# Two grouped attention scores at a time, each in one half of the array's rows

### What is the reference?

```
q = q.reshape(b, l, KVH, GROUPS, HD).transpose(0, 2, 3, 1, 4)
k = k.reshape(b, s, KVH, HD).transpose(0, 2, 1, 3)
v = v.reshape(b, s, KVH, HD).transpose(0, 2, 1, 3)
scores = jnp.einsum('bkgld,bksd->bkgls', q, k) * scale
scores = scores + encoder_attention_mask[:, :, None, :, :]
attn = jax.nn.softmax(scores, axis=-1)
out = jnp.einsum('bkgls,bksd->bkgld', attn, v)
out = out.transpose(0, 3, 1, 2, 4).reshape(b, l, H)
out = out @ Wo + bo
x = out + hidden_state
```

### Which lines change?

The queries of two heads of a group (g even and g odd) go to rows 0 to 47 and 64 to 111, and the keys of each key head to both halves. A score is a matmul over 48 rows, at row 0 or row 64 of the array, and two scores are issued one after the other, at the end of every odd head, for heads H + 3 and H + 4. The zero rows and their two memsets are gone. Loads of stacks are 6 for every 8 heads instead of 4, and keys are loaded twice. In the wide stage `load_context(2)` and `load_wk(1)` are moved behind `share_appended`, one wait for eight replaces eight waits before the additions of `bo`, and a weight split is spread over two places.

```diff
@@ -71,8 +71,8 @@
 
 
 
-    q_dram = nc.dram_tensor("gqa_queries", [LAYERS, B, 3, P, 4, L], F32, kind="Internal").ap()
-    k_dram = nc.dram_tensor("gqa_keys", [STEPS0, 3, P, KEYS], F32, kind="Internal").ap()
+    q_dram = nc.dram_tensor("gqa_queries", [LAYERS, B, 2, 3, KVH, 16, 2, L], F32, kind="Internal").ap()
+    k_dram = nc.dram_tensor("gqa_keys", [STEPS0, 3, 16, KVH, KEYS], F32, kind="Internal").ap()
     sems = []
     with ExitStack() as ctx:
         def sb(name, shape, dt=F32):
@@ -102,8 +102,8 @@
         k_h, k_l = (sb(n, [P, KEYS], F32R) for n in ("k_h", "k_l"))
 
 
-        q_s = sb("q_s", [P, 4, 2, 4, L], F32R)
-        k_s = sb("k_s", [P, 4, KEYS], F32R)
+        q_s = sb("q_s", [P, KVH, 2, L], F32R)
+        k_s = sb("k_s", [P, KVH, KEYS], F32R)
         v_raw = sb("v_raw", [KT, 3, P])
 
 
@@ -289,14 +289,14 @@
                 sp.wait_ge(q_lo, u + 1)
                 high, low = query_parts(u)
                 for part, src in enumerate((high, high, low)):
-                    sp.dma_start(q_dram[i, 4 * quad:4 * quad + 4, part, :, g, :].rearrange("b p l -> p b l"),
+                    sp.dma_start(q_dram[i, 4 * quad:4 * quad + 4, g % 2, part, :, :, g // 2, :].rearrange("b kv d l -> (kv d) b l"),
                                  src.rearrange("p (b l) -> p b l", b=4).bitcast(F32))\
                       .then_inc(q_stored[u % 2], 16)
 
             def store_keys(n):
                 sp.wait_ge(k_lo, n + 1)
                 for part, src in enumerate((k_h, k_l, k_h)):
-                    sp.dma_start(k_dram[n, part], src[:].bitcast(F32)).then_inc(k_stored, 16)
+                    sp.dma_start(k_dram[n, part].rearrange("d kv k -> kv d k"), src[:].bitcast(F32)).then_inc(k_stored, 16)
 
             def load_stacks(n, t):
 
@@ -305,14 +305,14 @@
                     sp.wait_ge(q_stored[u], 96 * (n // 4 + 1))
                 if n >= 1:
                     sp.wait_ge(s_ready, NH * (n - 1) + 8 * t + 8)
-                else:
-                    sp.wait_ge(cleared, 2)
                 for side in range(2):
-                    rows, heads = slice(64 * side, 64 * side + 48), slice(32 * t + 16 * side, 32 * t + 16 * side + 16)
-                    sp.dma_start(q_s[rows, t, side].rearrange("r g l -> r (g l)").bitcast(F32),
-                                 q_dram[n // B, n % B, :, heads].rearrange("x d g l -> x d (g l)"))\
+                    rows, kvs = slice(64 * side, 64 * side + 48), slice(2 * t, 2 * t + 2)
+                    for kv in range(2 * t, 2 * t + 2):
+                        sp.dma_start(q_s[rows, kv].rearrange("r g l -> r (g l)").bitcast(F32),
+                                     q_dram[n // B, n % B, side, :, kv].rearrange("x d g l -> x d (g l)"))\
+                          .then_inc(qk_landed[t], 16)
+                    sp.dma_start(k_s[rows, kvs].bitcast(F32), k_dram[n, :, :, kvs].rearrange("x d kv k -> (x d) kv k"))\
                       .then_inc(qk_landed[t], 16)
-                    sp.dma_start(k_s[rows, t, :].bitcast(F32), k_dram[n, :, heads]).then_inc(qk_landed[t], 16)
 
             load_rows(0)
             sp.dma_start(X[:, 0:4], a["x"][0:4].rearrange("b l d -> l b d")).then_inc(x_landed[0], 16)
@@ -409,7 +409,7 @@
                 if n >= 1:
                     pool.wait_ge(o_ready, KVH * (n - 1) + 4 * half + 4)
                 else:
-                    pool.wait_ge(cleared, 3)
+                    pool.wait_ge(cleared, 1)
                 heads = slice(4 * half, 4 * half + 4)
                 raw = v_raw[:].rearrange("k t (h d) -> k t h d", d=16)[:, :, heads]
                 for t in range(3):
@@ -690,11 +690,12 @@
                     return
                 n, kv, g = H // NH, H % NH // 4, H % 4
                 if H % 8 == 0:
-                    pe.wait_ge(qk_landed[kv // 2], 64 * (n + 1))
+                    pe.wait_ge(qk_landed[kv // 2], 96 * (n + 1))
                 if H >= 2:
                     pe.wait_ge(max_ready, H - 1)
-                pe.matmul(Sb[H % 2][0:L, 0:KEYS], q_s[:, kv // 2, kv % 2, g, :], k_s[:, kv // 2, :], start=True, stop=True)\
-                  .then_inc(s_ready, 1)
+                rows = slice(64 * (g % 2), 64 * (g % 2) + 48)
+                pe.matmul(Sb[H % 2][0:L, 0:KEYS], q_s[rows, kv, g // 2, :], k_s[rows, kv, :], start=True, stop=True,
+                          tile_position=(64 * (g % 2), 0)).then_inc(s_ready, 1)
 
             def turn(H):
                 pe.wait_ge(exp_done, H + 1)
@@ -844,16 +845,18 @@
             pe.wait_ge(q_lo, 4)
             for part in range(9):
                 values(0, part)
-            for H in range(3):
+            for H in range(4):
                 score(H)
             for n in range(STEPS0):
                 for s in range(NH):
                     H = NH * n + s
                     turn(H)
-                    score(H + 3)
                     if H >= 5 and H % 4:
                         weigh(H // 4 - 1, H % 4 - 1)
                     fill(n, s)
+                    if s % 2:
+                        score(H + 3)
+                        score(H + 4)
             for c in range(3):
                 weigh(QUADS0 - 1, c)
             spread_inv(STEPS0 - 1, 1)
@@ -1036,8 +1039,6 @@
                         norm(n - 1)
 
             vec.memset(ctx_raw[:, :, S:KEYS], 0.0).then_inc(pad_cleared, 1)
-            vec.memset(q_s[:].bitcast(F32), 0.0).then_inc(cleared, 1)
-            vec.memset(k_s[:].bitcast(F32), 0.0).then_inc(cleared, 1)
             vec.memset(v_s[:].bitcast(F32), 0.0).then_inc(cleared, 1)
             for t in range(3):
                 row_statistics(0, t)
@@ -1934,10 +1935,10 @@
                         load_wx(12 * i + 3, "q", i, 3)
                     elif u == 21:
                         load_wx(wv_split(i, 0), "v", i, 0)
-                    elif u == 28 and i == 0:
-                        load_wk(1)
-                        load_context(2)
                 share_appended(LAYER * i)
+                if i == 0:
+                    load_context(2)
+                    load_wk(1)
 
             load_norm(0)
             load_wx(0, "q", 0, 0)
@@ -2019,8 +2020,8 @@
                 if i == 0:
                     split_context(0)
                 pool.wait_ge(bo_landed, 16 * (i + 1))
+                pool.wait_ge(h_made, B * i + B)
                 for b in range(B):
-                    pool.wait_ge(h_made, B * i + b + 1)
                     pool.tensor_tensor(X[:, b, :], X[:, b, :], bo[:], ALU.add).then_inc(bo_added, 1)
 
             for i in range(2):
@@ -2139,8 +2140,8 @@
                     act.wait_ge(vec_made, 2)
                 for u in range(QUERY_USES):
                     query(i, u)
-                    if u == 1:
-                        for c in range(DC):
+                    if u < 2:
+                        for c in range(2 * u, 2 * u + 2):
                             split_wx(12 * i + 1, wo_h, c, SCALE)
                     elif 4 <= u < 8:
                         turned_row(i, u)
@@ -2541,10 +2542,11 @@
                 statistics(i, 1)
                 for u in range(QUERY_USES):
                     query(i, u)
-                    if u == 1:
-                        row(i, 4)
-                        for c in range(DC):
+                    if u < 2:
+                        for c in range(2 * u, 2 * u + 2):
                             split_wx(12 * i + 1, wo_h, wo_l, c)
+                        if u == 1:
+                            row(i, 4)
                     elif u == 2:
                         row(i, 5)
                     elif 4 <= u < 8:
```

### What did one profiled run look like?

One profiled execution on the slowest core, in us unless ns is written; L12 is line 12 of the kernel. 1 busy time (PEld: TensorE's weight loads), 2 busy tenths in 40 slices (PEclk: granted clock), 3 DMA queues, 4 the chain that ended last, 5 costly groups with the idle time before them and its releaser, 6 DMA issues. The chain is left out here.

```text
span 3212.1 us, 51029 instructions
## 1 busy us (share of the span) xinstructions
PE 2977.5 (93%) x17956; PEld 2728.3 (85%) x17956; DVE 1745.3 (54%) x4283; ACT 1666.0 (52%) x4136; POOL 1172.0 (36%) x987
## 2 busy tenths in 40 slices
PE   4889999999699979899999999989999999999699
PEld 4778888898588868889999999879999999999487
DVE  4779788888356674334444444453444444444431
ACT  2768788888245543444445444424444454454250
POOL 3123333232444412444545445422445444453200
PEclk7999999999889989999999999999999999999799
DMA  6444234321656648544435344356444344342111
GB/s 170 95 106 102 81 98 111 112 97 47 191 171 176 178 128 215 137 108 107 111 87 126 107 97 115 89 155 171 107 97 120 95 117 100 97 103 67 32 53 56
DMA packets 340298, 363.70 MB, mean 113 GB/s; under 512 B 203932, under 2 KB 263496, under 8 KB 340048
## 3 DMA queue, kind: packets, MB, share of 16 engines
q1 hardware_dynamic: 340048, 360.45, 42.3%
HBM read 274.45 MB, written 85.93 MB: 112 GB/s over the span
## 5 line engine op out<-in xcount | busy, mean ns | idle before, releaser
L2450 DVE TENSOR_TENSOR wide_pc_l<-wide_C,wide_pc_h 128x448 fp32r<-128x448 f32 x256 | 159.8, 625 | 382.8 <-ACT wide_pc_h L2098 382.8
L2238 PE MATMUL wide_A<-wide_ctx_h,wide_wk_l 128*128 128x376 f32 x1024 | 345.5, 337 | 0.0
L2238 PE MATMUL wide_A<-wide_ctx_l,wide_wk_h 128*128 128x376 f32 x1024 | 343.2, 335 | 0.0
L2238 PE MATMUL wide_A<-wide_ctx_h,wide_wk_h 128*128 128x376 f32 x1024 | 342.9, 335 | 0.0
L874 DVE CUSTOM_DVE_ANT_0 gqa_probs<-gqa_S,gqa_mask 112x375 f32<-112x375 f32 x512 | 278.3, 544 | 113.1 <-PE gqa_S L696 111.6
L2424 DVE SCALAR_TENSOR_TENSOR wide_k_l<-wide_A,wide_vecs,wide_k_h 128x375 fp32r<-128x375 f32 x256 | 155.4, 607 | 338.6 <-ACT wide_k_h L2067 338.6
L520 ACT ACTIVATE gqa_probs<-gqa_probs,gqa_neg_max 112x375 f32<-112x375 f32 x512 | 310.9, 607 | 13.9 <-DVE gqa_neg_max L874 13.9
L2067 ACT ACTIVATE wide_k_h<-wide_A,wide_vecs 128x375 fp32r<-128x375 f32 x256 | 146.9, 574 | 294.5 <-PE wide_A L2238 291.5
L2224 PE MATMUL wide_C<-wide_pt_h,wide_nat_l 125*128 125x448 f32 x768 | 286.2, 373 | 14.4 <-DVE wide_pc_l L2450 11.7
L704 PEld LDWEIGHTS gqa_T<-ident,gqa_probs 112*125 112x125 f32 x1536 | 232.7, 191 | 73.6 <-ACT gqa_probs L520 36.0
L509 ACT ACTIVATE gqa_pt_h<-gqa_T 125x336 fp32r<-125x336 f32 x512 | 231.0, 451 | 119.8 <-PE gqa_T L704 118.0
(11 more groups left out here) (397 smaller groups left out, 8366.7 us busy)
## 6 DMA issues: line engine op xcount, KB each, us to landing
wide_ctx_raw<-ctx_transposed SPq DMA_DIRECT2D x64, 752.0 KB, 7.0
wide_nat_raw<-in_ctx SPq DMA_DIRECT2D x64, 750.0 KB
wide_q<-wide_queries SPq DMA_DIRECT2D x64, 448.0 KB, 13.1
mha_k_s<-mha_keys SPq DMA_DIRECT2D x96, 188.0 KB, 3.1
wide_queries<-wide_pt_h SPq DMA_DIRECT2D x64, 224.0 KB, 2.8
wide_queries<-wide_pt_l SPq DMA_DIRECT2D x64, 224.0 KB, 3.4
wide_o<-wide_appended SPq DMA_DIRECT2D x64, 224.0 KB, 6.1
gqa_q_s<-gqa_queries SPq DMA_DIRECT2D x128, 84.0 KB
```

The costliest lines, as they stand in the source:

```text
L2238: last = pe.matmul(A[t % 2][:, 0:KEYS], l[:, c, cols], r[:, c, :], start=c == 0 and k == 0, stop=c == DC - 1 and k == 2)
L2450: vec.tensor_tensor(w_pc_l[:, c, :, cols], C[c % 2][:, 0:4 * L].rearrange("p (j l) -> p j l", j=4), w_pc_h[:, c, :, cols], ALU.subtract).t ...
```

### How long did it take before?

| | |
|---|---|
| median of 3 runs | 3219.5 us (3216.07 to 3221.88) |
| the profiled execution | 3214.05 us, span 3212.1 us |
| granted TensorE clock, mean | 0.965 |
| busy, whole span | TensorE 93%, VectorE 54%, ScalarE 52%, GpSimd 36% |
| 180 to 500 us | TensorE 292.24 us busy, VectorE 264.00, ScalarE 253.50; DMA share 0.34 |
| scores from 150 us to the last of the stage | 464 (the last starts at 793.2 us) |
| scores waiting for transfers of keys | 15.7 us, in 2 waits |
| VectorE waiting for scores | 111.6 us, in 223 waits |
| operations of ScalarE in a head, mean | exponential 607 ns, high part of the turn 451 ns |

### Faster or slower?

Change in run time: +2.9%.

The changed kernel takes 3314.63 us (median of 3 runs, 3313.46 to 3316.78) where the kernel before takes 3219.5 us: 95.1 us more, a ratio of 1.0292 (95% interval 1.0272 to 1.0313). The forecast was 3224 us, with 3250 us as its upper end. Of the kernel with single scores in halves, further down, two of four executions (3431.84 and 3450.65 us, granted clock 0.938 and 0.930) were in a slower state, and its time there is the median of the other two.

A forecast was written before the change was run, and what follows sets the result against it. The prediction took TensorE as the grouped stage's limit and, with the longer loop through VectorE, kept a pair at about 2.77 us. It summed 3219.5 + 5 + 3 - 3 = 3224 us, range 3185 to 3250.

The forecast's parts named there:

- so the pair stays at about 2.77 us: Grouped stage: a pair of heads keeps taking about 2.77 us, the saved score slot turning into waiting at the turn.
- the loop, at 2.76 us: Path through VectorE from one pair of scores to the next: 2.37 us bare, 2.76 us with the odd head's filling.
- the forecast's own sum: Whole kernel: 3219.5 + 5 (VectorE's extra operations) + 3 (start and key traffic) - 3 (wide stage) = 3224 us.
- the forecast's two legs: Loop's two parts: 1.60 us from pair to next odd turn, then 0.77 us bare to the next pair, 0.39 more filled.
- TensorE is the limit in the grouped stage: Grouped stage before the change: TensorE's row is filled without gaps, 1.386 us a head, 2.77 us a pair.
- The two scores stream together: Pair of scores on TensorE: if both tiles stream together, half of the pair's slots goes.
- So half of a pair's slots goes, up to 0.24 us: Score slots on TensorE: at most 0.16 to 0.24 us a pair removed, 41 to 61 us over 256 pairs.
- From the pair to the next odd turn 1.60 us: VectorE's leg: maximum 0.55 us after its score starts, 0.48 us, low half 0.50 us, some 0.07 us to release.
- From the odd turn to the next pair 0.77 us bare, 1.16 us filled: TensorE's leg: turn 0.29, weighing 0.42 and load 0.06 us, plus 0.39 us where the odd head has filling.
- VectorE's own extra operations cost 5 us: VectorE's extra operations fall into the loop at even heads; 5 us were put on them.
- If the loop closes 0.1 us sooner, 41 us are saved: Strongest way to the other side: freed slots go straight through, 0.08 us for each of 512 heads, giving 3180 us.
- Start-up 3 us, wide stage back 3 us: Two more transfers before the first pair and doubled key traffic add 3 us; reordered wide-stage transfers may return 3 us.

### Why was the prediction wrong?

The main cause of the 95 us is a loop through VectorE, closed by the order of issue. Scores stand at the end of the odd head H, so the maximum of head H + 3 comes late; VectorE makes the low half of head H only behind it; and the transposes of head H + 2 need that low half's bank. With VectorE's order swapped at even heads, so that the low half goes first, and nothing else changed, the changed kernel took 3251.65 us: 35.8 us over the kernel before instead of 95.1. So 59 us are this loop (35.8 and 95.1 us: each difference is to the executions of the kernel before taken beside it; between first and last score of the profiled executions it is 57.7 us). With full-array scores in the same place the same swap took 70.6 us down to 10.7.

The rest is 25 us that come with the halves of the array and 11 us that stay with pairs at the end of the odd head, with full-array scores and the loop open (35.8 = 25.1 + 10.7). Where the 11 us come from stays open.

The step that failed is "so the pair stays at about 2.77 us". The forecast had the loop, at 2.76 us, and set it against 2.77 us, the mean pair of the kernel before. A loop is a least time for every pair, and the pairs before were uneven: of the 223 whose scores start after 150 us the median took 2.66 us, 159 took less than 2.76 us and 67 less than 2.4. With each pair before raised to 2.76 us where it took less, the mean grows by 0.20 us, 51 us over 256 pairs. That is an estimate from the trace of the kernel before, with the forecast's own loop, and by it the forecast's own sum should have come to a slower kernel. The loop was also longer than forecast. With full-array scores in the same order, and nothing else changed, it measured 1.64 + 1.20 = 2.84 us by medians, for which the same estimate gives 67 us; 64.5 us more were measured between first and last score. With halves it measured 1.69 + 1.30 = 2.99 us, which gives 96 us; 98.1 were measured. The estimate takes every loop as long as the median one. What the forecast's two legs were short by, 0.08 and 0.23 us a pair, would alone be 20 and 59 us over 256 pairs.

Point by point:

- "TensorE is the limit in the grouped stage": right for the kernel before. In the changed one TensorE is still shown 93% busy over the span, but the stage is paced by the loop: in 191 of 223 pairs the odd turn starts less than 0.2 us behind the low half that it waits for, and with VectorE's order swapped in 21.
- "The two scores stream together": right. A pair in halves is over 0.42 us after its start, one alone lasts 0.421 us.
- "So half of a pair's slots goes, up to 0.24 us": wrong. The forecast priced the slot of a score among full-array products and put the change-over from the full array to halves and back at nothing. Around a pair in halves the weight loads no longer lie under the matmul ahead: with the pair directly behind the turn, from the turn to the second weighing it took 1.12 us in halves and 0.87 us over the full array. By median times those two kernels took 3264.64 and 3225.98 us, 38.7 us for 256 pairs, 0.15 us a pair, a cost where the forecast had a saving that was then lost in waiting. With single scores in halves in the old order, two change-overs a head instead of two a pair, the kernel took 3391.1 us, 168.5 us over before, a part of it at a lower granted clock; where both ran at a granted clock of 0.99 or more, a head took 0.30 us more.
- The Trainium skill, TensorEngine Tiling (Array Packing), Key Properties, states that a change of the tiling mode, not of the tile alone, drains TensorE. The traces agree: the load of the pair starts at the very time of its matmul, 545.36 us (its row names 0.38 us of idle time ahead of it), and so does the next full-array load, at 545.71 for 545.72 us, where with full-array scores in the same place it starts at 542.33 for 542.50. Over all turns directly behind a pair the load is 0.00 us ahead of its matmul with halves and 0.17 with the full array, by medians.
- "From the pair to the next odd turn 1.60 us": right in mechanism and nearly in size. In the pairs shown it was 1.60 us with full-array scores and 1.72 us in halves; the medians of 223 pairs are 1.64 and 1.69, the means 1.80 and 1.85.
- "From the odd turn to the next pair 0.77 us bare, 1.16 us filled": too short by 0.20 us. It measured 1.36 us filled (544.00 to 545.36 us, with two output products as filling); the medians of the changed kernel are 0.90 bare and 1.30 filled. About 0.1 us of it is the change into halves ahead of the pair, as full-array scores in the same place have 0.81 and 1.21. Most of what is left is the weighing: the 0.77 us were summed from slots of the old order, where a score took the slot behind the turn. The weighing now stands there, and its first matmul has 0.29 us to the next start, not 0.20.
- "VectorE's own extra operations cost 5 us": not measured by itself, and small. In all 223 pairs the low half starts 0.47 us behind its maximum, so nothing came between; the maximum starts 0.57 us after its pair at the median and 0.61 on average. That bounds such delays at about 11 us, an estimate (0.04 us for 256 pairs).
- "If the loop closes 0.1 us sooner, 41 us are saved": by the forecast's own reckoning 0.1 us a pair is 26 us.
- "Start-up 3 us, wide stage back 3 us": small, as forecast. First score 1.3 us later, everything behind the last score 0.9 us longer. The key traffic loaded twice moved the waits on it from 15.7 to 19.6 us in all, at the first score alone.

### What carries over to other kernels?

Before an issue is moved or grouped, follow the loop that it closes: which engine takes the product next, what stands behind it in that engine's program order, and who waits for that. Then set the loop against the single rounds and not against their mean: a loop as long as the mean round makes every shorter round longer and no longer round shorter. The cheap test is to swap the two operations on the consuming engine. Here it brought back 59 of 95 us without touching TensorE's order. Slots taken from the old neighbours don't hold for new ones.

Two products in halves of the array ran at the same time and still lost. Between full-array products a pair of 376 columns cost 0.15 us more than the same pair over the full array, and a single one 0.3 us. Price the way in and out with a trace; whether and from how many tiled products in a row they pay was not tried here.

### What did the hardware show that was not expected?

- A 48-row product between full-array ones: from the turn to the score 0.40 us and not 0.29 (medians 0.41 and 0.25), from the score to the next full-array product 0.36 us and not 0.24 (medians 0.35 and 0.24), although its duration is nearly the same (median 422 ns against 405).
- The first f32r product of 448 columns behind the transposes or a product in a half took 0.29 to 0.31 us to the next start; behind a full-array score it took 0.20 to 0.21.
- The share of busy time hides this: TensorE shows 495.40 us busy in the 500 us from 200 to 700 us in the slowest kernel of all, single scores in halves, and 474.98 us before. The number of matmuls in the same 500 us tells it: 2559 against 3114, 2683 in the changed kernel, 3074 in the control with full-array pairs behind the odd turn.
